# Left attention scores as three bfloat16 terms, looked up with float16 one-hots

### What is the reference?

```python
def _L1_gnn_ref(h, W, Wl, Wr, b, edge_index):      # last layer: 50000 edges, 3125 nodes, 4 heads of 64
    x = h @ W
    el = x @ Wl.T                                   # left scores, one row of 4 per node
    er = x @ Wr.T
    src, dst = (edge_index[0], edge_index[1])
    e = el[src] + er[dst]
    e = jnp.exp(jax.nn.leaky_relu(e, negative_slope=0.2))
    rowsum = jax.ops.segment_sum(e, src, num_segments=N)
    w = e / jnp.maximum(rowsum, EPS)[src]
    heads = [jax.ops.segment_sum(w[:, hd:hd + 1] * x[dst], src, num_segments=N) for hd in range(H)]
    out = jnp.stack(heads, axis=1)
    out = jax.nn.elu(out + b)
    return out.reshape(N, H * x.shape[1])
...
    h = jnp.maximum(_layernorm(x, axis=-1), 0.0)
    x = x + _L0_gnn_ref(h, edge_index, edge_type_8, ...)   # two relational convolutions
    h = jnp.maximum(_layernorm(x, axis=-1), 0.0)
    x = x + _L1_gnn_ref(h, L1_gnn_W, L1_gnn_Wl, L1_gnn_Wr, L1_gnn_b, edge_index)
```

### What was edited?

The table of left scores is complete in `el_tab` as before. VectorE then splits it into three bfloat16 terms in `el3`: it rounds, subtracts, rounds the rest, subtracts and rounds again. TensorE starts the attention stage when this is done. ScalarE copies the transposed one-hots as float16 instead of float32, and each chunk's product has 12 columns (three terms of four heads) instead of 4. VectorE sums the three terms with a reduction from PSUM into `zbuf`, waits for that, and adds the right scores in a second instruction.

```diff
--- before.py
+++ after.py
@@ -200,6 +200,7 @@
 
         column_of, ranks_i = lists[:, 4, :], lists[:, 6, :].bitcast(I32)
         turns_of, below_end = lists[0:1, 7, :].bitcast(I32), lists[:, 7, :]
+        el3 = lists[:, 5, 0:TILES * 3 * HEADS // 2].bitcast(BF16).rearrange("p (t a h) -> p t a h", a=3, h=HEADS)
         spans = (lists[0:TILES, 0:3, :].rearrange("p a c -> p (a c)")[:, 0:2 * (CHUNKS + TILES)]
                  .rearrange("p (a c) -> p a c", a=2))
 
@@ -268,7 +269,6 @@
         hot = sb("hot", [P, 16, P], F32)
         hots = sb("hots", [P, 16 * P], F32)
         hot16 = hots[:, 0:8 * P].bitcast(F16).rearrange("p (b n u) -> p b n u", b=4, u=4)
-        hotT = hots[:, 8 * P:16 * P].rearrange("p (a n) -> p a n", a=2)
         hotT16 = hots[:, 8 * P:12 * P].bitcast(F16).rearrange("p (a n) -> p a n", a=2)
         picks = sb("picks", [P, 4, PIECES], F32)
         zbuf = sb("zbuf", [P, 4, 4, HEADS], F32)
@@ -313,6 +313,7 @@
         hot3, turnT3, hotT3, looked3 = sem("hot3"), sem("turnT3"), sem("hotT3"), sem("looked3")
         z_sum, z_done, e_done, rhs_done = sem("z_sum"), sem("z_done"), sem("e_done"), sem("rhs_done")
         hot3_w, summed3, added3 = sem("hot3_w"), sem("summed3"), sem("added3")
+        el_done, z_read = sem("el_done"), sem("z_read")
         value_done, below, exp_done = sem("value_done"), sem("below"), sem("exp_done")
         out_done, out_stored = sem("out_done"), [sem(f"out_stored{n}") for n in range(3)]
 
@@ -696,7 +697,7 @@
                                          start=(h == 0), stop=(h == KH - 1))
                     last.then_inc(tab_prod, 1)
 
-            pe.wait_ge(tab_out, TILES)
+            pe.wait_ge(el_done, 1)
             pe.wait_ge(order_done, 2)
             for s in range(GROUPS + 4):
                 g = s - 4
@@ -714,8 +715,9 @@
                     at_least(pe, z_sum, g - 1)
                     ids = tile_ids(PE, by_src, g)
                     for u in range(4):
-                        last = pe.matmul(bank[4 + g % 2][:, u * HEADS:(u + 1) * HEADS],
-                                         hotT[:, g % 2, u * P:(u + 1) * P], el_tab[:, node_tile(ids[u], HEADS)],
+                        last = pe.matmul(bank[4 + g % 2][:, u * 3 * HEADS:(u + 1) * 3 * HEADS],
+                                         hotT16[:, g % 2, u * P:(u + 1) * P],
+                                         el3[:, bass.ds(ids[u], 1), :, :].rearrange("p t a h -> p (t a h)"),
                                          start=True, stop=True)
                     last.then_inc(looked3, 1)
                 if s < GROUPS:
@@ -843,7 +845,7 @@
                 if s < GROUPS:
                     act.wait_ge(turnT3, s + 1)
                     at_least(act, looked3, s - 1)
-                    act.activation(hotT[:, s % 2, :], turn16[s % 2][:, 0:512], ACT.Copy).then_inc(hotT3, 1)
+                    act.activation(hotT16[:, s % 2, :], turn16[s % 2][:, 0:512], ACT.Copy).then_inc(hotT3, 1)
                 k = tile_at(T3, s)
                 for k in [k for k in range(TILES) if T3[k] == s]:
                     act.wait_ge(value_done, k + 1)
@@ -1339,14 +1341,24 @@
                     keep_order(1, by_src)
             link(dve.drain())
 
+            dve.wait_ge(tab_out, TILES)
+            rest = el_tab[:, :].rearrange("p (t h) -> p t h", h=HEADS)
+            for n in range(3):
+                link(dve.tensor_copy(el3[:, :, n, :], rest))
+                if n < 2:
+                    link(dve.tensor_tensor(rest, rest, el3[:, :, n, :], ALU.subtract))
+            dve.nop().then_inc(el_done, 1)
+
             def scores(g):
                 a = 4 * (g % 4)
                 for u in range(4):
                     dve.wait_ge(landed[a + u], 16 * (2 * len(range(a + u, NCOL, RING)) + g // 4 + 1))
                 dve.wait_ge(looked3, g + 1)
                 at_least(dve, e_done, g - 3)
-                dve.tensor_tensor(zbuf[:, g % 4, :, :],
-                                  bank[4 + g % 2][:, 0:4 * HEADS].rearrange("p (u h) -> p u h", u=4),
+                dve.tensor_reduce(zbuf[:, g % 4, :, :], bank[4 + g % 2][:, 0:12 * HEADS].rearrange(
+                    "p (u a h) -> p u h a", u=4, a=3), AX.X, ALU.add).then_inc(z_read, 1)
+                dve.wait_ge(z_read, g + 1)
+                dve.tensor_tensor(zbuf[:, g % 4, :, :], zbuf[:, g % 4, :, :],
                                   arows[:, a:a + 4, OD:TW], ALU.add).then_inc(z_sum, 1)
                 dve.wait_ge(z_sum, g + 1)
                 zf = zbuf[:, g % 4, :, :].rearrange("p u h -> p (u h)")
```

### Where does the old version spend its time?

How to read it: one execution, slowest core, us unless ns; L and a number is a source line. 1 busy time by engine, 2 the same in 40 slices (tenths; PEclk the granted TensorE clock), 3 DMA queues, 4 the chain that set the end, 5 groups by cost and what they waited for, 6 DMA issues and landing times.

```text
span 1925.5 us, 31788 instructions
## 1 busy us (share of the span) xinstructions
PE 1662.5 (86%) x7477; PEld 1068.3 (55%) x7477; DVE 1486.8 (77%) x4838; ACT 843.7 (44%) x2293; POOL 1342.6 (70%) x1381
## 2 busy tenths in 40 slices
PE   7999899689899999997878887888688888888886
PEld 3556455456556655554445554554466656666564
DVE  8999877477577777538888888887577777777776
ACT  3422476255555555535555565654122222322222
POOL 0177775577777777747777777777577777777774
PEclk9999899699999999998999999999677887877887
DMA  6322111456656655543333333333111111111111
GB/s 218 135 84 89 55 56 58 128 140 167 161 148 164 157 159 155 156 139 99 107 106 106 106 107 104 107 107 106 49 34 34 34 34 34 36 34 33 34 34 27
DMA packets 102651, 184.98 MB, mean 96 GB/s; under 512 B 33442, under 2 KB 45196, under 8 KB 102476
## 3 DMA queue, kind: packets, MB, share of 16 engines
q0 software_dynamic: 56480, 117.16, 25.0%
q1 hardware_dynamic: 45996, 65.80, 9.7%
HBM read 126.06 MB, written 56.79 MB: 95 GB/s over the span
## 4 chain that ended last, share of the span: by engine, by line
POOL 37%; PE 25%; issue 14%; DVE 9%; DMA 8%; ACT 1%; DVEq 0%; POOLq 0%; ACTq 0%; SPq 0%
POOL arena L461 20%; POOL arena L449 17%; PE bank L605 10%; DMA arena<-y_rows,dst_idx 7%; PE bank L494 6%; DVE arena L1176 4%; PE turn L511 2%; PE turn L513 2%; DVE arena L1173 2%; PE turn L494 1%; PE turn L593 1%; DVE acc L1209 1%; PE turn L488 1%; DMA arena<-attention_rows,src_idx 1%; PE bank L647 1%
## 5 line engine op out<-in xcount | busy, mean ns | idle before, releaser
L449 POOL DMA_INDIRECT arena<-y_rows,dst_idx x782 | 754.3, 965 | 282.9 <-issue 208.1
L605 PE MATMUL bank<-arena,hot 128*128 x1664 | 481.9, 412 | 131.7 <-DMA arena<-y_rows,dst_idx 85.6
L461 POOL DMA_INDIRECT arena<-attention_rows,src_idx x416 | 403.8, 971 | 139.3 <-issue 125.2
L605 PEld LDWEIGHTS bank<-arena,hot 128*128 128x128 f32 x1664 | 294.4, 196 | 315.3 <-issue 287.4
L1209 DVE TENSOR_TENSOR acc<-bank,acc 128x256 f32 (+1 forms) x832 | 350.5, 421 | 100.5 <-PE bank L605 67.0
L709 PE MATMUL bank<-arena,hot 128*128 128x260 f32 x832 | 327.1, 524 | 72.6 <-DVE acc L1209 72.0
L494 PE MATMUL bank<-arena,hT 128*128 128x512 f32 x700 | 331.0, 602 | 1.8 <-ACT arena L764 1.7
L437 POOL DMA_INDIRECT slots<-arena x176 | 182.5, 1037 | 140.5 <-DVE arena L1070 84.4
L709 PEld LDWEIGHTS bank<-arena,hot 128*128 128x128 f32 x832 | 181.9, 248 | 177.5 <-ACT hot L841 81.8
L1209 DVE TENSOR_TENSOR xb<-bank,xb 128x256 f32 x416 | 172.4, 414 | 59.7 <-PE bank L605 55.1
L511 PE MATMUL turn<-arena 128*128 128x416 f16 (+1 forms) x608 | 208.9, 344 | 5.4 <-ACT arena L734 5.4
(11 more groups left out here) (236 smaller groups left out, 1983.3 us busy)
## 6 DMA issues: line engine op xcount, KB each, us to landing
y_rows<-arena SPq DMA_DIRECT2D x200, 256.0 KB, 2.6
arena<-y_rows,dst_idx POOLq DMA_INDIRECT x782, 2.8
arena<-attention_rows,src_idx POOLq DMA_INDIRECT x416, 2.5
arena<-in_L_gnn_W SPq DMA_DIRECT2D x16, 256.0 KB, 4.6
out<-arena SPq DMA_DIRECT2D x24, 128.0 KB, 2.0
slots<-arena POOLq DMA_INDIRECT x176
xb<-in_x SPq DMA_DIRECT2D x1, 1280.0 KB, 9.6
xb<-in_x SPq DMA_DIRECT2D x1, 1152.0 KB
```

Of the source, the lines that this page charges most:

```text
L449: pool.indirect_dma_start(out=ring_rows[layer][:, c % RING, :], out_offset=None, in_=y_dram[layer], in_offset=bass.IndirectOffsetOnAxis(ap ...
L461: pool.indirect_dma_start(out=arows[:, s, :], out_offset=None, in_=tab_dram, in_offset=bass.IndirectOffsetOnAxis(ap=by_src.idx[:, c:c + 1] ...
L605: last = pe.matmul(sum_ps[p % 3][:, v * D:(v + 1) * D], hot[:, ring_slot(g, 2 * h + v), :], ring_rows[layer][:, bass.ds(places[2 * h + v], ...
```

### How long did it take before?

| | |
|---|---|
| time, median of 3 runs | 1926.54 us (1924.59 to 1927.41) |
| time of the profiled execution | 1927.28 us |
| span of the profiled execution | 1925.5 us |
| busy share of the span: TensorE, VectorE, ScalarE, GpSimd | 86%, 77%, 44%, 70% |
| mean granted TensorE clock, as a share of full speed | 0.915 |
| first gather of the attention stage starts | 1375.68 us |
| last gather of the attention stage starts | 1904.88 us |

### What happened to the run time?

Slower: a run takes 0.64% more time than it did.

The changed kernel takes 1936.81 us (median of 4 runs, 1933.02 to 1940.17) against 1926.62 us for the kernel before (4 runs, 1924.59 to 1927.41). The ratio is 1.0064, with a 95% interval of 1.0049 to 1.0079: slower by 0.64%. The two medians by themselves are 10.2 us, or 0.53%, apart, which lies inside that interval. The profiled execution of after took 1940.17 us, with a span of 1938.4 us, 12.9 us over the span of before.

A forecast was written before the change was run, and what follows sets the result against it. GpSimd's 416 gathers were taken to bound the attention stage, 529 us with issue time. The kernel's 1926.5 us plus 0.25 us for the last score step, gathers perhaps a few tenths slower, gave 1926.8 us, between 1923.8 and 1930.0 us.

The forecast's parts named there:

- GpSimd's gathers set the pace of the attention stage: Attention stage: 416 gathers of 971 ns with 125.2 us of issue time between them, together 529 us, fill it.
- the saving on TensorE would be worth nothing: Attention look-ups on TensorE: more than half of 96.3 us in 84 groups goes, but becomes idle time.
- more than half of 1.1 us: TensorE's look-ups in the attention stage: the part of about 1.1 us a group expected to go.
- way to a slower end: TensorE's lower clock stretches last sums by 2 us, busier VectorE lengthens gathers by 3 us: 1931.5 us; over 0.2% slower 0.10.
- the added step on VectorE: One 48-element reduction and one wait in each group: 0.2 to 0.25 us, covered by 0.9 us of waiting for gathers.
- Splitting the table: Five small VectorE instructions after the table's last copy: about 1 us, hidden beside the last store and first gathers.
- the forecast path: After the last gather, from its landing through the scores to the last sums: the longer score step adds 0.25 us once.
- so no gather is delayed: Attention stage: VectorE's waits cover the added step and a slot is asked for again only four groups later.
- the gathers perhaps a few tenths slower: GpSimd's gathers beside a busier VectorE: perhaps a few tenths of a us on top of 1926.5 + 0.25.
- a busier VectorE lengthens gathers by 3 us: Part of the slower case of 1931.5 us: 3 us in all on the gathers; slower by over 0.2% had chance 0.10.

### Why was the prediction wrong?

The prediction was 1926.8 us, no change within 0.2%. Measured were 1936.81 us, slower by 0.64%.

**That GpSimd's gathers set the pace of the attention stage** was right. In the changed kernel they fill the stage as before, and GpSimd's idle time there is 139.4 us against 139.3.

**That the saving on TensorE would be worth nothing** was right. The look-ups fell from 124.3 to 43.3 us, 0.78 us a group, about the forecast "more than half of 1.1 us". With the float16 look-ups alone, and VectorE's step left as it was, the kernel took 1928.72 us against 1927.56 us for the kernel before on the same chip, a ratio of 1.0004 (0.9992 to 1.0016). The granted clock was nearly the same (0.81 of full speed before, 0.79 after, from 1400 to 1900 us), and in that look-up kernel it was 0.80 without any loss. The prediction's way to a slower end, a lower clock that stretches the last sums by 2 us, was not borne out: the last run of sums took 5.23 us for 14 matmuls, against 5.83 us for 16 before.

**That the added step on VectorE takes 0.2 to 0.25 us a group and finds room in its waits** was right as far as it went: it took 0.24 us, and VectorE still waits 102.1 us in the stage. Splitting the table was hidden, too, its five instructions running from 1376.86 to 1378.29 us (1.4 us, for a forecast of about 1), before the first gather started at 1379.17 us. Behind the last gather the end came 0.5 us later, for a forecast of 0.25, and not by the forecast path alone: the last score step began behind other work of VectorE instead of on the landing.

**The step that failed is "so no gather is delayed", with "the gathers perhaps a few tenths slower".** The argument was about waits: a slot is refilled four groups later, so a later VectorE delays no gather. That holds, as GpSimd waits no more than before. But it took the length of a gather as given, 971 ns. It was 992 ns after the change, and 416 of them make 9.1 us more. That is the whole growth of the attention stage (9.0 us) and most of the 12.9 us by which the profiled execution was longer; the medians are 10.2 us apart. This is the main cause: the added step, standing between a group's landing and the weighing of its rows, moves VectorE's burst of weighings by 0.24 us against GpSimd's gathers, onto the place where a weighing stretches a gather. Gathers at which a weighing had begun 0.05 to 0.25 us before went from 60 to 144 of 416; they took 1.035 us in the kernel before and 1.047 us after, the others 0.958 and 0.962 us. 84 more at 0.085 us over the others' length is 7.1 us, and the rest is the others' own few ns and the strength of each hit. Gathers that met no VectorE instruction with two operands in SBUF took 0.944 us before and 0.943 us after, so nothing else made them longer.

That it is the place and not the work was shown by three runs. With an unused reduction on a single partition put into the kernel before, the gathers took 996 ns and the kernel 1939.37 us against 1927.56. On 128 partitions it was 997 ns. And with the changed kernel's reduction done before the wait for the landed rows, every instruction still there, the gathers took 969 ns and the kernel 1928.91 us against 1925.58 on its chip. Moving the burst further on didn't give the time back: with two and with four small instructions more in the changed kernel, the gathers took 983 and 985 ns. Fewer weighings then stood just ahead of a gather (78 and 68 instead of 144), but with four the instruction that makes the one-hots, which also reads two operands from SBUF, met 42 gathers, and these took 1.098 us. The prediction named "a busier VectorE lengthens gathers by 3 us" as part of its slower end: the effect was looked for in the right instruction, but as a matter of amount, and at a third of its size. What the trace of before did show is that the length varied: 94 gathers of 416 already took 1.00 us or more against 0.94 us for most of the others.

Why a weighing stretches a gather is shown in part. Over eight profiles a gather took 1.036 us when a weighing (or one of the instructions that finish the output of a tile of nodes) had started 0.20 us ahead of it, and 1.140 us when it had started 0.10 us ahead: a weighing that ends 0.1 us later makes the gather 0.1 us longer. When it started at the same moment or up to 0.05 us later, the gather took 0.944 us. With an addition of a sum in the same places, an instruction as long but with one input from PSUM, it was 0.943 us. That the second SBUF operand is what matters rests on this comparison; no run changed where an operand of the weighing lies. The gather behaves as if it had to wait, shortly after its start, until an instruction that reads two operands from SBUF has ended. The Trainium skill, "SBUF — State Buffer", section "Who interferes with whom", says that a `tensor_tensor` with both inputs in SBUF contends with GpSimd's reads, and that `tensor_reduce` never does on trn2. The traces agree on the first by these numbers. The second is hardly tested here, as the added reduction read PSUM; one or 128 partitions of it made no difference (996 and 997 ns). Which access of the gather is held up, the reading of its 128 indices or another, no run here separates.

Left open is a smaller part. In the profiled execution of the changed kernel the first attention gather started 3.5 us later than before, and with the reduction moved ahead the kernel was still slower by 0.18% (0.08 to 0.28%) with a stage as short as before. Over the eight profiles that start lay between 1373.6 and 1379.8 us: on average 1375.5 us in the three kernels without the split table and 1378.3 us in the five with it, though nothing of the change runs before the last copy of the table. Most of the spread arises in the two convolution stages, where the diff changes nothing, and whether the difference is more than their scatter was not settled.

### What carries over to other kernels?

Where one engine's steady instruction stream sets the pace, look not only for what it waits for but at the spread of its instruction's own length: here 94 of 416 gathers were already stretched before the change, and that was where the price lay. Work that is released by the landing of a transfer starts at a set distance from the instruction that issued it, so even 0.24 us in front of the heavy instructions, harmless by every count of waits, moved them onto the next gathers. Put work that doesn't need the landed data ahead of the wait for it; that one moved wait took 9 us off the stage here. Pauses were the worse remedy: two and four small instructions more gave 983 and 985 ns a gather, against 969 ns with the wait moved.

### What did the runs show of the hardware that was not expected?

- An indirect gather of 128 rows issued by GpSimd occupies it for 0.94 us undisturbed, and for up to 1.2 us when VectorE is inside an instruction with two SBUF operands shortly after the gather's start. Whichever starts first seems to win: with the weighing starting together with the gather the gather stays at 0.944 us, and the weighing takes 0.45 us instead of 0.42 (45 cases in the eight profiles).
- A stretched gather with its issue time takes 1.34 us, and two steps of weighing and adding take 2 x 0.67 us, so one hit in a burst can lead to the next. It often doesn't: in the changed kernel 41% of the hit gathers were followed by another hit, against 31% of the others, and in the kernel before 14% of both.
- A four-element memset on one partition with a wait on its own end took 0.12 us from one to the next, 0.06 us of it busy (416 of them, 25.8 us busy and 22.8 us of idle time before them), where 16-element instructions on 128 partitions take 0.17 us.
